# Reordering ScalarE, VectorE and the last product step in an attention and triangle product kernel

## What was changed

VectorE takes the maxima of all heads first and then attT, the statistics, the split of the maxima and, last but for the aggregation, `lo_split`. ScalarE takes the second exponential ahead of the copy of keys and queries. In step 4 of a product stage (`s.products` is false) TensorE takes the gate product ahead of the output product, and the turns and copies of x stand ahead of those of p; VectorE normalises x there ahead of p. Steps 0 to 3 keep their order.

```diff
--- before.py
+++ after.py
@@ -265,24 +265,17 @@
                         nc.vector.tensor_tensor(y[b][:], bank_v[:, QT * D:2 * QT * D].rearrange("p (t c) -> p t c", t=QT), x_bias[b][:],
                                                 ALU.add).then_inc(y_set, 1)
                     maximum(2)
-                    if s.has(2):
-                        b = s.buf(2)
-                        dve.wait_ge(hi_split, s.row(3))
-                        if s.has(0):
-                            dve.wait_ge(packed_moved[s.buf(0, 4)], (s.turn(0, 4) + 1) * (16 * PACK_DMAS))
-                        nc.vector.tensor_tensor(parts[b][:, K_LO:Q_LO - 1:Q_LO - K_LO, :], bank_kq[:].rearrange("p (a t) -> p a t", a=2),
-                                                parts[b][:, K_HI:Q_HI + 1:Q_HI - K_HI, :].bitcast(F32), ALU.subtract).then_inc(lo_split, 1)
                     maximum(3)
+                    if s.has(-3):
+                        dve.wait_ge(recip_turned, s.row(-2))
+                        wait(dve, proj_done, s.row(-3))
+                        nc.vector.tensor_tensor(attT[:], bank_v[:, QT * D:2 * QT * D], heads[:, OUT], ALU.mult).then_inc(att_set, 1)
                     if s.has(4):
                         b = s.buf(4)
                         dve.wait_ge(x_loaded[s.buf(4, 4)], (s.turn(4, 4) + 1) * 16)
                         for t in range(QT):
                             last = nc.vector.bn_stats(stats[b][:, t, :], x_in[s.buf(4, 4)][:, t, :])
                         last.then_inc(stats_set, 1)
-                    if s.has(-3):
-                        dve.wait_ge(recip_turned, s.row(-2))
-                        wait(dve, proj_done, s.row(-3))
-                        nc.vector.tensor_tensor(attT[:], bank_v[:, QT * D:2 * QT * D], heads[:, OUT], ALU.mult).then_inc(att_set, 1)
                     if s.has(0):
                         b = s.buf(0)
                         if s.has(4):
@@ -291,6 +284,13 @@
                         nc.vector.tensor_copy(max_hl[b][:, :, 0:2 * H:2], row_max[b][:]).then_inc(max_hi_set, 1)
                         dve.wait_ge(max_hi_set, s.row(1))
                         nc.vector.tensor_tensor(max_hl[b][:, :, 1:2 * H:2], row_max[b][:], max_hl[b][:, :, 0:2 * H:2], ALU.subtract).then_inc(max_split, 1)
+                    if s.has(2):
+                        b = s.buf(2)
+                        dve.wait_ge(hi_split, s.row(3))
+                        if s.has(0):
+                            dve.wait_ge(packed_moved[s.buf(0, 4)], (s.turn(0, 4) + 1) * (16 * PACK_DMAS))
+                        nc.vector.tensor_tensor(parts[b][:, K_LO:Q_LO - 1:Q_LO - K_LO, :], bank_kq[:].rearrange("p (a t) -> p a t", a=2),
+                                                parts[b][:, K_HI:Q_HI + 1:Q_HI - K_HI, :].bitcast(F32), ALU.subtract).then_inc(lo_split, 1)
                     if s.has(4):
                         b = s.buf(4)
                         if not s.has(0):
@@ -319,13 +319,13 @@
                                                  scale=SCALE).then_inc(p_set, 1)
 
                     exps(0)
+                    exps(1)
                     if s.has(2):
                         act.wait_ge(kq_done, s.row(3))
                         if s.has(0):
                             act.wait_ge(packed_moved[s.buf(0, 4)], (s.turn(0, 4) + 1) * (16 * PACK_DMAS))
                         nc.scalar.activation(parts[s.buf(2)][:].rearrange("p (a n) t -> p a n t", a=2)[:, :, 0:BLOCKS:2, :],
                                              bank_kq[:].rearrange("p (a n t) -> p a n t", a=2, n=1).to_broadcast([P, 2, 2, T]), ACT.Identity).then_inc(hi_split, 1)
-                    exps(1)
                     exps(2)
                     if s.has(3):
                         act.wait_ge(zT_done, s.row(4))
@@ -846,6 +846,7 @@
             def __init__(self, quarter, it, j):
                 self.quarter, self.it, self.j = quarter, it, j
                 self.last = isinstance(it, int) and it == ITS - 1
+                self.products = quarter < QUARTERS
 
             def group(self, k):
                 return self.it * SLOTS + ((self.quarter - 1) * EG + self.j + k)
@@ -1043,12 +1044,16 @@
                             dve.wait_ge(p_copied, (quarter + 1) * NB * BH + P_AHEAD)
                         statistics(1 - b, s.place(3))
                     if s.has(1):
-                        dve.wait_ge(pT_done, s.group(1))
-                        normalise(1 - b, s.place(1), s.group(2))
                         buf = (j + 1) % SLOTS
+                        if s.products:
+                            dve.wait_ge(pT_done, s.group(1))
+                            normalise(1 - b, s.place(1), s.group(2))
                         dve.wait_ge(x_loaded[buf], s.x_uses(1) * 16)
                         dve.wait_ge(xT_done, s.group(1))
                         normalise_x(1 - b, buf, s.place(1), act_share(quarter))
+                        if not s.products:
+                            dve.wait_ge(pT_done, s.group(1))
+                            normalise(1 - b, s.place(1), s.group(2))
                     if s.has(3):
                         dve.wait_ge(stats_set, s.group(4))
                         dve.wait_ge(pn_set, s.group(2))
@@ -1075,11 +1080,21 @@
                     nc.scalar.activation(p_acc[quarter % 2][:, :, cols].rearrange("p k c -> p c k"), bank_p[j % 2][:].rearrange("p (c k) -> p c k", c=4),
                                          ACT.Identity).then_inc(p_copied, 1)
 
-                def copy(b, count):
-                    act.wait_ge(pT_done, count)
-                    nc.scalar.activation(pT[b][:].rearrange("p a b -> p (a b)"), bank_T[:], ACT.Identity, bias=one_col[:, 0:1]).then_inc(pT_copied, 1)
-                    act.wait_ge(xT_done, count)
-                    nc.scalar.activation(xT[b][:].rearrange("p a b -> p (a b)"), bank_X[:], ACT.Identity, bias=one_col[:, 0:1]).then_inc(xT_copied, 1)
+                def copy(b, count, p_first):
+                    def copy_p():
+                        act.wait_ge(pT_done, count)
+                        nc.scalar.activation(pT[b][:].rearrange("p a b -> p (a b)"), bank_T[:], ACT.Identity, bias=one_col[:, 0:1]).then_inc(pT_copied, 1)
+
+                    def copy_x():
+                        act.wait_ge(xT_done, count)
+                        nc.scalar.activation(xT[b][:].rearrange("p a b -> p (a b)"), bank_X[:], ACT.Identity, bias=one_col[:, 0:1]).then_inc(xT_copied, 1)
+
+                    if p_first:
+                        copy_p()
+                        copy_x()
+                    else:
+                        copy_x()
+                        copy_p()
 
                 def normalise_x(b, buf, place, share):
                     for k in range(share):
@@ -1102,7 +1117,7 @@
                         act.wait_ge(y_set, s.group(-1) + Y_AHEAD)
                         nc.scalar.activation(gate[b][:].rearrange("p k c -> p (k c)"), bank_g[b][:], ACT.Sigmoid).then_inc(gate_set, 1)
                         if s.has(1):
-                            copy(1 - b, s.group(2))
+                            copy(1 - b, s.group(2), s.products)
 
                 for quarter in steps(act, slot, 0):
                     if quarter == 0:
@@ -1110,7 +1125,7 @@
                             act.wait_ge(tokens_set, 1)
                         act.wait_ge(x_loaded[0], 16)
                         normalise_x(0, 0, (0, 0), act_share(0))
-                        copy(0, 1)
+                        copy(0, 1, True)
 
             @block.tensor
             def _(pe):
@@ -1142,8 +1157,9 @@
                                                     start=(t == 0), stop=(t == JT - 1))
                     last.then_inc(p_done, 1)
 
-                def turn(b, count):
-                    for normal, bank_, normal_set, turned in ((pn[b], bank_T, pn_set, pT_done), (xn[b], bank_X, xn_set, xT_done)):
+                def turn(b, count, p_first):
+                    both = ((pn[b], bank_T, pn_set, pT_done), (xn[b], bank_X, xn_set, xT_done))
+                    for normal, bank_, normal_set, turned in (both if p_first else both[::-1]):
                         pe.wait_ge(normal_set, count)
                         if turned is xT_done:
                             pe.wait_ge(xn_scaled, count)
@@ -1158,22 +1174,32 @@
                     if quarter > 0:
                         s = Slot(quarter, it, j)
                         b = j % 2
-                        pe.wait_ge(pT_copied, s.group(1))
-                        pe.wait_ge(gated_set, s.group(-1) + GATED_AHEAD)
-                        for k in range(GK):
-                            last = nc.tensor.matmul(bank_z[b][:, k * D:(k + 1) * D], pT[b][:, k, :], w[:, 0], start=True, stop=True)
-                        last.then_inc(z_done, 1)
-                        pe.wait_ge(xT_copied, s.group(1))
-                        pe.wait_ge(gate_set, s.group(-1) + GATE_AHEAD)
-                        for k in range(GK):
```

(26 more changed lines are left out.)

## The computation

```python
# x: (1, 256, 256, 128) f32; 4 heads of 32
def attention(z):                      # over the second index of each row r
    zn = (z - mu) * rsqrt(var + 1e-5) * ln_g + ln_b
    q, k, v = split(zn @ w_qkv + b_qkv)
    attn = softmax(einsum('brqhd,brkhd->brhqk', q, k) / sqrt(32))
    return z + einsum('brhqk,brkhd->brqhd', attn, v) @ w_proj + b_proj

def tri_mul(z, outgoing):
    zn = layer_norm(z)
    a = sigmoid(zn @ w_ag + b_ag) * (zn @ w_ap + b_ap)
    b = sigmoid(zn @ w_bg + b_bg) * (zn @ w_bp + b_bp)
    p = einsum('bijc,bkjc->bikc' if outgoing else 'bjic,bjkc->bikc', a, b)
    p = layer_norm(p) @ w_z + b_z
    return p * sigmoid(zn @ w_g + b_g)

x = attention(x)
for outgoing in (True, False):
    x = x + tri_mul(x, outgoing)
```

## Where the time went without the edit

| | |
|---|---|
| time, median of 3 runs | 4263.28 us (4261.51 to 4267.07) |
| profiled execution | 4265.54 us, span 4263.7 us |
| PE busy | 3876.6 us (91%) |
| PEld busy | 3333.7 us (78%) |
| ACT busy | 3097.5 us (73%) |
| DVE busy | 2948.7 us (69%) |
| POOL busy | 1879.1 us (44%) |
| mean granted clock | 0.976 |

### Profiler output for the unedited kernel

One profiled execution on the slowest core, in us unless ns is written; L12 is line 12 of the kernel. 1 busy time (PEld: TensorE's weight loads), 2 busy tenths in 40 slices (PEclk: granted clock), 3 DMA queues, 4 the chain that ended last, 5 costly groups with the idle time before them and its releaser, 6 DMA issues. The chain is left out here.

```text
span 4263.7 us, 121930 instructions
## 1 busy us (share of the span) xinstructions
PE 3876.6 (91%) x35360; PEld 3333.7 (78%) x35360; DVE 2948.7 (69%) x10981; ACT 3097.5 (73%) x6214; POOL 1879.1 (44%) x3120
## 2 busy tenths in 40 slices
PE   7999999999999999987999589999879995899998
PEld 5777777777777777776777479999767784799997
DVE  4666666666666666657998327777879993377778
ACT  5777777777777777767999447777879993577777
POOL 4444444444444444434444115555644441155556
PEclk9999999999999999998999799999989997999999
DMA  4666666666666666655787799998447777999984
GB/s 120 161 160 164 160 163 161 160 165 159 163 162 160 165 160 162 163 133 145 225 233 222 237 352 343 332 333 285 139 146 222 227 241 241 349 344 331 333 279 138
DMA packets 728658, 910.16 MB, mean 213 GB/s; under 512 B 49056, under 2 KB 413088, under 8 KB 724384
## 3 DMA queue, kind: packets, MB, share of 16 engines
q1 hardware_dynamic: 728480, 908.26, 70.9%
HBM read 471.87 MB, written 234.88 MB: 166 GB/s over the span
## 5 line engine op out<-in xcount | busy, mean ns | idle before, releaser
L252 DVE TENSOR_REDUCE at_row_max<-at_bank_s 128x2 f32<-128x512 f32 x1024 | 704.2, 688 | 522.2 <-PE at_bank_s L369 522.1
L318 ACT ACTIVATE at_pT<-at_bank_sT 128x512 f32<-128x512 f32 x1024 | 594.1, 611 | 89.3 <-PE at_bank_sT L381 89.2
L337 ACT ACTIVATE at_packed<-at_bank_T 32x1024 fp32r<-32x1024 f32 x256 | 260.4, 1017 | 436.3 <-PE at_bank_T L449 436.3
L381 PE MATMUL at_bank_sT<-at_packed 128*128 128x256 f32 x2048 | 446.7, 303 | 88.1 <-ACT at_pT L318 86.4
L369 PE MATMUL at_bank_s<-at_packed 96*128 96x256 f32 x2048 | 503.4, 328 | 1.3 <-DMA at_packed<-at_parts 1.0
L226 POOL TENSOR_TENSOR at_var_eps<-at_mean_var,at_eps 128x2 f32<-128x2 f32 x256 | 49.9, 195 | 969.1 <-DVE at_mean_var L299 969.1
L381 PEld LDWEIGHTS at_bank_sT<-at_packed 128*128 128x128 f32 x2048 | 312.9, 190 | 143.8 <-issue 107.8
L220 POOL TENSOR_SCALAR at_xn<-at_x_in,at_mean_var,at_rstd 128x128 f32<-128x128 f32 x512 | 402.7, 795 | 0.6
L369 PEld LDWEIGHTS at_bank_s<-at_packed 96*128 96x128 f32 x2048 | 333.7, 192 | 15.9 <-DMA at_packed<-at_parts 1.3
L719 ACT ACTIVATE po_xn<-po_x_in,po_rstd_shift 128x128 f32<-128x128 f32 x512 | 295.6, 589 | 23.0 <-POOL po_rstd_shift L633 23.0
L719 ACT ACTIVATE pi_xn<-pi_x_in,pi_rstd_shift 128x128 f32<-128x128 f32 x512 | 297.0, 592 | 20.4 <-POOL pi_rstd_shift L633 20.4
(11 more groups left out here) (206 smaller groups left out, 11311.9 us busy)
## 6 DMA issues: line engine op xcount, KB each, us to landing
at_packed<-at_parts SPq DMA_DIRECT2D x1024, 192.0 KB, 3.3
ab<-po_ab_out SPq DMA_DIRECT2D x16, 4096.0 KB, 23.5
to_a_in<-ab SPq DMA_DIRECT2D x128, 512.0 KB, 5.1
to_b_in<-ab SPq DMA_DIRECT2D x128, 512.0 KB, 6.7
ab<-pi_ab_out SPq DMA_DIRECT2D x16, 4096.0 KB, 23.5
ti_a_in<-ab SPq DMA_DIRECT2D x128, 512.0 KB, 5.0
ti_b_in<-ab SPq DMA_DIRECT2D x128, 512.0 KB, 6.9
at_x_in<-in_x SPq DMA_DIRECT2D x256, 128.0 KB, 2.9
```

Of the source, the lines that this page charges most:

```text
L252: nc.vector.tensor_reduce(row_max[s.buf(0)][:, :, h], bank_s[h % 2][:].rearrange("p (t k) -> p t k", t=QT), AX_X, ALU.max).then_inc(row_ma ...
L318: nc.scalar.activation(pT[s.buf(-1)][pair][:, t, :, :].rearrange("p h q -> p (h q)"), bank_sT[t][:], ACT.Exp, scale=SCALE).then_inc(p_set, 1)
L337: nc.scalar.activation(packed[s.buf(0, 4)][MAX_ROWS, :, QUERIES, :], bank_T[MAX_ROWS, T:2 * T].rearrange("p (a t) -> p a t", a=1).to_broad ...
L381: last = nc.tensor.matmul(bank_sT[t][:, i * T:(i + 1) * T], packed[b][:, h, KEYS, t * P:(t + 1) * P], packed[b][:, h, QUERIES, :], start=T ...
```

## Timing with the edit

Slower: a run takes 6.1% more time than it did.

The changed kernel takes 4524.36 us (median of 4 runs, 4521.72 to 4524.94) against 4263.61 us before: a ratio of 1.0606, 95% interval 1.059 to 1.0622.

The account below looks back on a forecast made before the run. Attention was taken as bound by TensorE, nearly gapless over 7.3 us slots, until the change closed a longer 8.15 us loop. The sum was 4263 + 218 - 10 = 4471 us, predicted as 4470 us, range 4400 to 4550.

Parts of the forecast that it names:

- a loop through SyncE's queue: Attention: moved subtraction releases packing transfers, input load queues behind, next statistics and subtraction wait for it; +218 us.
- The loop's length: Attention slot: 4.4 + 2.8 + 0.1 + 0.85 = 8.15 us against a 7.3 us slot, so 0.85 us more a slot.
- TensorE's wait of 0.33 us a slot for the second exponential: Attention, last transposed score matmul: wait goes with the exponential first, at most 0.33 x 256 = 85 us.
- a new wait: Attention: with the slot 0.85 us longer, TensorE's saved 0.33 us is lost in waiting again.
- the case that the loop did not close: Attention: load early enough or loop shorter, only TensorE's 0.33 us counts, about 4168 us; chance of faster 0.06.
- The last product step: Two products, 32 groups each: gate product first removes perhaps a third of VectorE's 0.57 us sigmoid wait; -10 us net.

## Afterwards

### Why the prediction was right in its direction and cause, and 54 us short

**The main cause: a loop through SyncE's queue.** Before, SyncE's input load was issued behind transfers that VectorE's subtraction releases, and landed 1.3 us ahead of its use. The change put the subtraction behind the statistics that use this load. From then on each slot's statistics wait for a load that stands in the queue behind the packing transfers that the previous slot's subtraction releases, and that subtraction comes 0.91 us after its own statistics. Once round takes 8.37 us; the slot was 7.27 us. That makes 255 x 1.10 = 281 us, where the kernel became 261 us slower. Three runs bind the loss to this loop: with the input load issued ahead of the packing transfers and the changed order kept on all compute engines, the kernel took 4197.25 us, faster than before; with the subtraction's move as the only change it took 4571.73 us; and with the input load only ahead of the residual load the loop was shorter by one issue and the kernel took 4371.33 us. The Trainium skill, "DMA: Bandwidth & Descriptors", section "Anatomy of one DMA — SWDGE (gpsimd) path", says that the DMA engines do not wait on semaphores and that any such wait happens on the issuing sequencer before dispatch. The traces agree: the input load needs nothing from the subtraction, and yet it was issued 4.55 us behind it before and 4.48 us behind it after the change, as it stood behind SyncE's wait for it.

**The loop's length.** The prediction said that this loop would set the slot, at 8.15 us against 7.3 us. The loop and its steps (packing transfers, residual load, input load, landing, statistics, subtraction) were right, and its length was 0.22 us too small, a little in each step: from the subtraction to the issue of the input load 4.48 us (0.80 + 2.83 + 0.85), not 4.4, which the prediction took from the load of the slot before; from the issue to the statistics 2.98 us, not 2.8 + 0.1; from the statistics to the subtraction 0.91 us, not 0.85. Together 8.37 us instead of 8.15. The slot before was taken as 7.3 us from a single timeline where the average is 7.27. The two misses, 0.22 and 0.03 us, times 255 are some 65 us: attention lost 281 us where 218 were forecast.

**TensorE's wait of 0.33 us a slot for the second exponential.** The prediction said that this wait would go and that its 0.33 us would be lost in a new wait. That was right for this change: the wait vanished and TensorE waited about 1 us a slot for the split of the maxima (115.5 us in 120 slots). For the case that the loop did not close, the prediction counted the full 0.33 us as gained, 85 us in all. That was too much. With the subtraction put back between the maxima, and the exponential still first, attention gained 21 us: the copy of keys and queries ends later, VectorE's chain to the split of the maxima moves with it, and TensorE waits 0.32 us there. With the subtraction last and the load issued ahead of the packing transfers it gained (7.27 - 7.07) x 255, about 50 us, and TensorE's matmuls then wait for the normalised row in half of the slots.

**The last product step.** The prediction said that with the gate product first a third of VectorE's wait for the sigmoid, 0.57 us a group, would go, and put this at -10 us. It gave 9.8 us in each of the two products, -19.6 us: nearly the whole wait went, not a third (once in a window that had held 18), and the group became about 0.31 us shorter (9.8 / 32). The 0.57 us was itself too large for a typical group, as one of the 18 waits was 2.6 us long; the others make some 0.45 us. The kernel in which only the subtraction moved kept its product stages at the old length, so the gain is this piece's. Which of its moves (products, turns and copies, VectorE's order) makes it, no run separated.

**The sum.** 4264 + 281 - 20 = 4525 us, against 4524.36 measured and 4470 forecast. The two misses partly cancelled by luck: 63 us too little lost in attention, 10 us too little gained in the product steps.

### What to carry to other kernels

When an instruction moves within an engine's order, follow what it releases, through the in-order queue of transfers, to everything issued behind it: a load that depends on nothing can become late because it stands behind transfers that do. If that load feeds an instruction ahead of the moved one, a loop closes, and its length is the sum of issue times, landing time and the compute between; compare it with the slot before anything else. Issue loads that need nothing ahead of transfers that must wait: here that one move took the changed kernel from 4524.36 to 4197.25 us, 70 us under the kernel before. And a wait that ends on the bottleneck engine is worth only what the next chain to arrive there leaves of it.

### What the runs showed of the hardware that was not expected

The landing time of a load went with what was issued just before it. The same 128 KB input load landed in 2.4 us at the median when it was issued right after the output store and ahead of the packing transfers, in 2.9 us behind the residual load, and in 3.2 us directly behind the four packing transfers. The residual load, of the same size, does the same: 3.2 us directly behind the packing transfers, 2.9 us when it changes places with the input load. The time to issue the input load on SyncE changed as well: 0.34 us ahead of the packing transfers, 0.68 to 0.77 us behind them. The Trainium skill, "DMA: Bandwidth & Descriptors", section "Queues, rings and completion order", says that each DMA engine consumes the descriptors of a ring in order; the landing times agree with that, but no run here separated waiting in the ring from the transfer itself. Taking the landing as fixed made the gain expected from putting the input load ahead of the residual load 0.2 us a slot too large.
